# Graph attention and experts on one core: six slots for gathered rows, and VectorE's weights ahead of the last block's additions

## The chip, the cores and the metric

The kernel runs on one core of a Trainium2 chip. The metric is the device time of one execution in microseconds (us), as the median of several runs; lower is better. The core's engines are TensorE (PE in the rows, PEld for its weight loads), VectorE (DVE), ScalarE (ACT), GpSimd (POOL) and SyncE (SP). SyncE and ScalarE queue plain transfers, and GpSimd the gathers and scatters by an index list.

## What is computed

One layer over a graph of 6250 nodes of 256 features and 206250 edges sorted by target: a normalisation, graph attention with four heads, a linear attention over all nodes, their sum with the input, and a mixture of eight experts of which each node takes two. The part that matters here is the graph attention:

```python
e = jax.nn.leaky_relu(a_src[src] + a_dst[dst], NEG_SLOPE)
emax = jax.lax.stop_gradient(jax.ops.segment_max(e, dst, num_segments=N))
ex = jnp.exp(e - emax[dst])
denom = jax.ops.segment_sum(ex, dst, num_segments=N)
alpha = ex / denom[dst]
msg = h[src] * alpha[:, :, None]
out = jax.ops.segment_sum(msg, dst, num_segments=N)
```

The kernel subtracts a bound of the maximum that it knows per target node, keeps sums of `ex` and of `h * ex` side by side (65 columns a head), and divides at the end.

## The kernel before

The first 80 us or so make a table in memory with one row of 264 numbers a node (`node_table`: four heads of 64 features and a one, then the source's four logit parts). Then a loop runs over 403 blocks (`BLOCKS`) of 512 edges; edge j of four (`SUB`) on each of 128 partitions. The edges are sorted, so a block's targets lie in at most two windows of 32 nodes.

Every engine has its own copy of the loop over n, and they meet only at semaphores. For one block:

- GpSimd, `body` at L1243: four gathers (L1246), 128 table rows each, into slot `n % SL` of `rows`. From block SL on it first waits for `block_ps`, TensorE's sums of the block that had the slot.
- VectorE, `prepare(n + 3)` (L1662 on): the 0/1 mask of which edge goes to which of 32 window nodes (L1668) and the targets' numbers `dsel` (L1664 to L1667).
- TensorE, `turn` (L1418) transposes the mask into `ps_s`; ScalarE, `mask_copy` (L1308), copies it out; TensorE, `node_logits` (L1422), multiplies it with `dsel` so that each edge has its target's logit.
- VectorE, `logits(n)` (L1676 to L1678); ScalarE, the exponential (L1312), into a corner of `ps_p`; VectorE, `weigh(n)` (L1684): mask times exponential, 512 columns, into one of two buffers `wts`. It waits for `ex_ready` and, since there are two buffers, for the sums of block n-2.
- TensorE, L1436: 16 products, four sub-blocks by four heads, each with 32 columns of weights and 65 of rows; a product of this type is recorded as two MATMUL and two LDWEIGHTS, so 32 of each. Head h fills partitions 32h to 32h+31 of `ps_p`. The last one counts `block_ps`.
- VectorE, `accumulate(n)` (L1687 to L1692): two additions of `ps_p` into the sums in `acc`, after the wait for `block_ps`; it counts `block_done`.

TensorE's order in a block is: `node_logits(n+1)`, wait for the logits of n, `turn(n+2)`, wait for the weights of n and for `block_done` of block n-2, the sums of n, and then what else the block index assigns to it. VectorE's order is in `body` (L1698):

```python
logits(n, s)
if not isinstance(n, int) or n >= 1:
    accumulate(n - 1, (s + 3) % SL)
weigh(n, s)
if ahead == 3 or n + 3 < BLOCKS:
    prepare(n + 3, s + 3)
```

Beside the block's own work, tables by n hand out other stages: projections of the linear attention (blocks 4 to 55), its keys and queries (up to about block 150), then rounds that close the nodes whose edges are all done, and 28 tiles of experts (`carried`), whose weights SyncE loads. SENDS gives GpSimd four scatters (L334) after the gathers in a few late blocks. After block 402 comes a tail stage with the other expert tiles, some 300 us, which the change does not touch.

`carve` lays buffers out in `region`, 14400 numbers a partition. `under` reuses its start for what only the first stage needs: the table rows, weights, and `att` and `tmp`.

Of the kernel before, what the change touches and what calls it, by code (L numbers as in the profile page):

```python
# [22 lines left out]
DIM = 256  # L23
TILES = -(-N_NODES // P)
# [12 lines left out]
SUB = 4  # L37
# [3 lines left out]
ACC_C = N_PAD // WIN + 1  # L41
REGION = 14400
WINDOWS = -(-N_NODES // WIN)
# [756 lines left out]
def main_stage(nc, g):  # L800
# [11 lines left out]
    TAIL = 120 * HC  # L812
    SL = 4
    XG = 7
# [9 lines left out]
    FREE_FROM = C0 + C_STEP * (X_GROUPS - 1) + BASE_AT + XG + 2  # L824
    FREE_FROM += (-FREE_FROM) % SL
    CARRY_AT, CARRY_STEP = BLOCKS - 146, 5
# [44 lines left out]
    wts = carve(2, SUB * G_HEADS, WIN).rearrange("p s (j h) w -> p s j h w", h=G_HEADS)  # L871
    over_rows = used[0]
    rel = carve((BLOCKS + 1) * SUB)
    lg = carve(2, SUB, G_HEADS)
# [82 lines left out]
    assert TURNED_X <= TAIL  # L957
    att = under(2, DIM)
    tmp = under(1, DIM)[:, 0, :]

# [21 lines left out]
    with ExitStack() as ctx:  # L982
# [25 lines left out]
        self_done = sem("self_done")  # L1008
        h_ps, h_ready, w_mean, k_seen = sem("h_ps"), sem("h_ready"), sem("w_mean"), sem("k_seen")
        xT_in = [sem(f"xT_in{i}") for i in range(XT)]  # L1010
# [17 lines left out]
        base_out = sem("base_out")  # L1028
        kmax_ready, kmax_T, kdiag, kmax_ps = sem("kmax_ready"), sem("kmax_T"), sem("kdiag"), sem("kmax_ps")
        kv_loaded = [sem(f"kv_loaded{i}") for i in range(2)]  # L1030
# [232 lines left out]
        def _(act):  # L1263
# [52 lines left out]
            def projections(n):  # L1316

                a = n - A0
                if 0 <= a < TILES:
                    act.wait_ge(scales, X_GROUPS + 1)  # L1320
                    if a >= XR:
                        act.wait_ge(a_base, a - XR + 1)
                    act.activation(xr[:, a % XR, :], x_all[:, a, :], ACT.Identity,
                                   bias=r_bias[:, a:a + 1], scale=un_scale[:, a:a + 1]).then_inc(a_xr, 1)
                a = n - A0 - 2
                if 0 <= a < TILES:
                    act.wait_ge(a_qkv_ps, a + 1)
                    if a >= 2:
                        act.wait_ge(qkv_out[a % 2], 16 * (a // 2))
                        act.wait_ge(k_seen, a - 1)  # L1330
                    act.activation(qkv[:, a % 2, 0:3 * HID], ps_x[2 + a % 2][:, 0:3 * HID], ACT.Copy,
                                   scale=r_scale[:, a:a + 1]).then_inc(a_qkv, 1)
# [50 lines left out]
        def _(pe):  # L1383
# [72 lines left out]
            def keys(n):  # L1456
                if n == K0:
                    pe.wait_ge(kmax_ready, 1)
                    pe.transpose(ps_x[0][:, 0:P], kmb[:, :], ident[:, :]).then_inc(kmax_T, 1)
                elif n == K0 + 2:  # L1460
                    pe.wait_ge(kdiag, 1)
                    pe.matmul(ps_x[1][:, 0:HID], ones[:, :], cmat[:, :], start=True, stop=True).then_inc(kmax_ps, 1)
# [71 lines left out]
        def _(dve):  # L1534
# [163 lines left out]
            def body(n, s, ahead=3):  # L1698
                logits(n, s)
                if not isinstance(n, int) or n >= 1:  # L1700
                    accumulate(n - 1, (s + 3) % SL)
                weigh(n, s)
                if ahead == 3 or n + 3 < BLOCKS:
                    prepare(n + 3, s + 3)
# [5 lines left out]
            def projections(n):  # L1710
                a = n - A0 - 1
# [29 lines left out]
                if 0 <= a < TILES:  # L1741
# [5 lines left out]
                    else:  # L1747
                        own.do(dve.tensor_tensor(kmb[r, :], kmb[r, :], k, ALU.max))
                    dve.sem_inc(k_seen, 1)
                    if a == TILES - 1:  # L1750
                        own.do(dve.tensor_tensor(kmb[0:N_MEM, :], kmb[0:N_MEM, :], mem_k[:, :], ALU.max))
                        own.do(dve.memset(mem_v[:, HID:HID + 4], 1.0))
                        dve.sem_inc(kmax_ready, 1)

# [741 lines left out]
```

## Time and profile before

| | us |
|---|---|
| median of 3 runs | 2904.91 |
| lowest, highest | 2902.52, 2906.09 |
| the profiled execution | 2903.52 |
| its span, first to last instruction | 2901.8 |

The span is what the rows divide; 1.7 us lie around it. A group's row names line, engine and operation, the tiles out<-in, then busy time and the mean of one, and then the engine's idle time just before them with what ended it. "remote" as a releaser is a semaphore event whose instruction the view does not name; "issue" is an engine that waited for nothing that is shown. A timeline's row has start and length, and in brackets the idle time before it. The ends of matmuls are modelled.

### The profile page before, as it was taken

The numbers are of one execution on the slowest core, as the hardware profiler recorded it, in microseconds if no ns is written. First come the engines' busy times: TensorE is split into PE (matmuls) and PEld (weight loads), VectorE is DVE, ScalarE is ACT, GpSimd is POOL, SyncE is SP. The second block draws the span as 40 slices with busy tenths as digits, with TensorE's granted clock in tenths as the row PEclk, the third lists the DMA queues.
The fourth block names the chain that finished last, engine by engine and source line by source line (L and its number), as shares of the span: only waits on it lengthen the run. The fifth ranks groups of instructions, "written<-read, shape, count | busy, mean of one in ns | idle before, by whom it ended". The sixth has DMA issues, their size and how long they took to land. (4 is left out here: it accounts for less than half of the span.)

```text
span 2901.8 us, 56527 instructions
## 1 busy us (share of the span) xinstructions
PE 1662.0 (57%) x17359; PEld 1269.1 (44%) x17359; DVE 1538.4 (53%) x5813; ACT 689.0 (24%) x2083; POOL 1782.0 (61%) x1803
## 2 busy tenths in 40 slices
PE   6566664546666334444444456666666565557894
PEld 5334443434444223333333345554554454346783
DVE  5544445556666444544544645655565656453443
ACT  4222221112221122022122034224222332313220
POOL 1666666666666666666666666656656666655774
PEclk9665655655555555555555567777777677668997
DMA  9356555534454443365365466577556765547887
GB/s 298 109 162 166 163 159 150 174 97 123 121 156 116 118 128 103 109 179 150 109 180 149 128 198 213 163 212 214 173 173 200 211 186 158 150 122 219 247 231 208
DMA packets 317810, 480.53 MB, mean 166 GB/s; under 512 B 77670, under 2 KB 241592, under 8 KB 312892
## 3 DMA queue, kind: packets, MB, share of 16 engines
q0 software_dynamic: 90960, 237.28, 30.9%
q1 hardware_dynamic: 217420, 231.05, 25.7%
q10 hardware_dynamic: 9120, 8.49, 0.9%
q8 instruction: 143, 2.34, 0.3%
q14 instruction: 167, 1.37, 0.1%
HBM read 399.71 MB, written 110.47 MB: 176 GB/s over the span
## 5 line engine op out<-in xcount | busy, mean ns | idle before, releaser
L1246 POOL DMA_INDIRECT region<-node_table,src_idx x1612 | 1576.5, 978 | 923.9 <-remote 487.5
L1436 PE MATMUL ps_p<-region 128*32 128x65 f32 x12896 | 409.3, 293 | 787.6 <-DVE region L1684 610.5
L1436 PEld LDWEIGHTS ps_p<-region 128*32 128x32 f32 x12896 | 312.6, 153 | 895.3 <-DVE region L1684 687.9
L1692 DVE SCALAR_TENSOR_TENSOR acc<-ps_p,region,acc 128x65 f32 x806 | 193.2, 281 | 800.6 <-remote 745.0
L1312 ACT ACTIVATE ps_p<-region 128x16 f32<-128x16 f32 x403 | 75.3, 187 | 1042.6 <-issue 526.9
L1308 ACT ACTIVATE region<-ps_s 128x128 f32<-128x128 f32 x403 | 111.4, 276 | 818.2 <-PE ps_s L1418 370.3
L1684 DVE TENSOR_TENSOR region<-region,ps_p 128x512 f32<-128x512 f32 x403 | 273.4, 679 | 29.7 <-ACT ps_p L1312 17.4
L1418 PE MATMUL ps_s<-ident,region 128*128 128x128 f32 x403 | 169.8, 421 | 207.6 <-DVE region L1678 110.6
L1422 PEld LDWEIGHTS ps_s<-region 128*128 128x128 f32 x806 | 215.8, 294 | 72.4 <-issue 47.7
L1418 PEld LDWEIGHTS ps_s<-ident,region 128*128 128x128 f32 x403 | 105.0, 260 | 227.5 <-DVE region L1678 121.4
L1422 PE MATMUL ps_s<-region 128*128 128x32 f32 x806 | 190.3, 326 | 3.7 <-issue 3.5
L1452 PE MATMUL ps_x<-region 128*128 128x384 f32 x196 | 132.1, 825 | 0.0
L2372 PE MATMUL ps_eu<-region 128*128 128x256 f32 x448 | 114.0, 412 | 25.3 <-DVE region L2416 15.8
L1665 DVE SCALAR_TENSOR_TENSOR region<-drep,region 128x8 f32<-128x8 f32 x403 | 91.5, 227 | 65.3 <-DVE region L1664 48.9
L2307 POOL DMA_INDIRECT out_dram<-acc,rows_of x56 | 90.5, 1617 | 47.5 <-issue 37.5
L1668 DVE TENSOR_TENSOR region<-region 128x128 f32<-128x128 f32 x403 | 114.6, 284 | 0.0
L2372 PEld LDWEIGHTS ps_eu<-region 128*128 128x128 f32 x448 | 92.4, 209 | 42.9 <-DVE region L2416 17.4
L1664 DVE TENSOR_SCALAR region<-drep,region 128x8 f32 x403 | 95.9, 238 | 14.0 <-issue 10.7
L2384 PE MATMUL ps_ey<-region 128*128 128x256 f32 x448 | 101.3, 379 | 0.0
L1676 DVE TENSOR_TENSOR region<-region,ps_s 128x16 f32<-128x16 f32 x403 | 68.0, 169 | 60.0 <-issue 29.1
L2297 POOL DMA_INDIRECT acc<-y_rows,acc x70 | 70.4, 1006 | 36.6 <-issue 20.4
L2384 PEld LDWEIGHTS ps_ey<-region 128*128 128x128 f32 x448 | 83.0, 190 | 10.4
(370 smaller groups left out, 2666.6 us busy)
## 6 DMA issues: line engine op xcount, KB each, us to landing
region<-in_W_dram SPq DMA_DIRECT2D x84, 512.0 KB
expert_in<-run_rows SPq DMA_DIRECT2D x280, 130.0 KB
region<-node_table,src_idx POOLq DMA_INDIRECT x1612
acc<-in_W_dram SPq DMA_DIRECT2D x28, 512.0 KB
region<-expert_in SPq DMA_DIRECT2D x47, 260.0 KB
acc<-base_rows SPq DMA_DIRECT2D x13, 896.0 KB
qkv_rows<-region SPq DMA_DIRECT2D x49, 194.0 KB
run_rows<-acc SPq DMA_DIRECT2D x35, 260.0 KB
```

The source lines that it names most:

```text
L1246: pool.indirect_dma_start(out=rows[:, s, j, :], out_offset=None, in_=table[:, :], in_offset=bass.IndirectOffsetOnAxis(ap=src_idx[:, n * SU ...
L1308: act.activation(maskT[:, s % 2, :], ps_s[s % 2][:, 0:P], ACT.Copy).then_inc(maskT_ready, 1)
L1418: pe.transpose(ps_s[s % 2][:, 0:P], mask[:, s % SL].rearrange("p j w -> p (j w)"), ident[:, :]).then_inc(maskT_ps, 1)
L1422: pe.matmul(ps_s[s % 2][:, 2 * P:2 * P + SUB * 8], maskT[:, s % 2, :], dsel[:, s % SL].rearrange("p j c -> p (j c)"), start=True, stop=Tru ...
L1436: m = pe.matmul(ps_p[s % 2][h * WIN:(h + 1) * WIN, 0:HC], wts[:, s % 2, j, h, :], rows[:, s, j, h * HC:(h + 1) * HC], start=j == 0, stop=j ...
L1452: m = pe.matmul(ps_x[2 + a % 2][:, 0:3 * HID], xT_tiles[:, a % XT, c, :], w_q[:, c, :], start=c == 0, stop=c == KC - 1)
L1664: own.do(dve.tensor_scalar(t8[:, 0, :], drep[:, bass.ds(c, 1), :].squeeze(1), here[:, 0, at(n)], None, ALU.mult))
L1668: own.do(dve.tensor_tensor(mask[:, s % SL], bcast(rel[:, bass.ds(n * SUB, SUB)], 2, WIN), bcast(win, 1, SUB), ALU.is_equal))
L1684: dve.tensor_tensor(wts[:, s % 2], bcast(mask[:, s], 2, G_HEADS), bcast(ex_ps(s), 3, WIN), ALU.mult).then_inc(w_ready, 1)
L1692: m = dve.scalar_tensor_tensor(out=a, in0=ps_p[s % 2][:, 0:HC], scalar=here[:, k, at(n)], in1=a, op0=ALU.mult, op1=ALU.add)
L2372: m = pe.matmul(ps_u[2 * (n % 2) + f // 2][:, (f % 2) * MT:(f % 2 + 1) * MT], w1s[n % WS][:, c, f * P:(f + 1) * P], xeT[:, n % 2, c, :], s ...
L2384: m = pe.matmul(ps_y[n % 2][:, b * DIM:(b + 1) * DIM], hidT[:, n % 2, c, b * P:(b + 1) * P], w2s[n % WS][:, c, :], start=c == 0, stop=c == ...
```

## The change

It makes six slots of four (`SL = 6`), so GpSimd's first wait for a slot comes with block 6. `FREE_FROM`, a block index from which other work starts, was rounded up to a multiple of SL and now is to one of SUB, 4 in both cases. The slots take more of `region`, which grows to 17400, and `att` and `tmp` get places of their own instead of places under the slots. Two semaphores, `k_seen` and `kmax_ready`, become counts on top of two that are no longer used (`Since`). In VectorE's `body` the weights of block n now stand ahead of the additions of block n-1.

```diff
-REGION = 14400
+REGION = 17400
...
-    SL = 4
+    SL = 6
...
-    FREE_FROM += (-FREE_FROM) % SL
+    FREE_FROM += (-FREE_FROM) % SUB
...
+    att, tmp = carve(2, DIM), carve(DIM)
...
-    att = under(2, DIM)
-    tmp = under(1, DIM)[:, 0, :]
...
-        h_ps, h_ready, w_mean, k_seen = sem("h_ps"), sem("h_ready"), sem("w_mean"), sem("k_seen")
+        h_ps, h_ready, w_mean = sem("h_ps"), sem("h_ready"), sem("w_mean")
+        k_seen = Since(h_ps, TILES)
...
-        kmax_ready, kmax_T, kdiag, kmax_ps = sem("kmax_ready"), sem("kmax_T"), sem("kdiag"), sem("kmax_ps")
+        kmax_ready, kmax_T, kdiag, kmax_ps = Since(dlog, 1), sem("kmax_T"), sem("kdiag"), sem("kmax_ps")
...
             def body(n, s, ahead=3):
                 logits(n, s)
+                weigh(n, s)
                 if not isinstance(n, int) or n >= 1:
-                    accumulate(n - 1, (s + 3) % SL)
-                weigh(n, s)
+                    accumulate(n - 1, (s + SL - 1) % SL)
                 if ahead == 3 or n + 3 < BLOCKS:
                     prepare(n + 3, s + 3)
```

VectorE's queue in one of the first blocks, with its waits, before:

```order
L1678 TENSOR_TENSOR region<-region,ps_s 128x16 [waits dve_steps]
L1687 TENSOR_LOAD region
L1687 ISA x2
L1692 ISA [waits block_done,block_ps]
L1692 SCALAR_TENSOR_TENSOR acc<-ps_p,region,acc 128x65
L1692 ISA
L1692 SCALAR_TENSOR_TENSOR acc<-ps_p,region,acc 128x65
L1684 TENSOR_TENSOR region<-region,ps_p 128x512 [waits block_ps,ex_ready]
L1663 TENSOR_LOAD region
```

and in the changed kernel, same place:

```order
L1678 TENSOR_TENSOR region<-region,ps_s 128x16 [waits dve_steps]
L1684 TENSOR_TENSOR region<-region,ps_p 128x512 [waits block_ps,ex_ready]
L1687 TENSOR_LOAD region
L1687 ISA x2
L1692 ISA [waits block_done,block_ps]
L1692 SCALAR_TENSOR_TENSOR acc<-ps_p,region,acc 128x65
L1692 ISA
L1692 SCALAR_TENSOR_TENSOR acc<-ps_p,region,acc 128x65
L1663 TENSOR_LOAD region
```

The weights (L1684) moved from behind the additions to ahead of them; their own wait for `block_ps` is for the block two back.

GpSimd's queue at the start of the loop, before:

```order
L1246 DMA region<-node_table,src_idx 128x264 [waits table_out1,table_out0,src_in,sd_ready,mix_loads]
L1246 DMA region<-node_table,src_idx 128x264 x15
L1246 DMA region<-node_table,src_idx 128x264 [waits block_ps]
L1246 DMA region<-node_table,src_idx 128x264 x3
L1246 DMA region<-node_table,src_idx 128x264 [waits block_ps]
```

and in the changed kernel:

```order
L1246 DMA region<-node_table,src_idx 128x264 [waits table_out1,table_out0,src_in,sd_ready,mix_loads]
L1246 DMA region<-node_table,src_idx 128x264 x23
L1246 DMA region<-node_table,src_idx 128x264 [waits block_ps]
L1246 DMA region<-node_table,src_idx 128x264 x3
L1246 DMA region<-node_table,src_idx 128x264 [waits block_ps]
```

The first wait for a slot moved from the 17th gather to the 25th; from there on every fourth gather waits, as before. The queues of the other engines are in the same order as before.

## Rows read from the trace of the kernel before

**Rows 1.** The page: engines' busy time, and the clock granted in 40 slices.

```profile
PE 1662.0 (57%) x17359; PEld 1269.1 (44%) x17359; DVE 1538.4 (53%) x5813; ACT 689.0 (24%) x2083; POOL 1782.0 (61%) x1803
...
PEclk9665655655555555555555567777777677668997
```

**Rows 2.** The page: the costliest groups, busy time, and idle time before them.

```profile
L1246 POOL DMA_INDIRECT region<-node_table,src_idx x1612 | 1576.5, 978 | 923.9 <-remote 487.5
...
L1692 DVE SCALAR_TENSOR_TENSOR acc<-ps_p,region,acc 128x65 f32 x806 | 193.2, 281 | 800.6 <-remote 745.0
```

**Rows 3.** Line L1692: idle time ended by each releaser, us and times.

```profile
  remote: 745.0, 332
```

**Rows 4.** Timeline of a light block: start, length, instruction, idle time before it.

```profile
1049.78 0.95 POOL L1246 DMA_INDIRECT region<-node_table,src_idx  x1 [0.30 <-issue]
1051.89 0.28 ACT L1308 ACTIVATE region<-ps_s 128x128 f32<-128x128 f32 x1 [2.82 <-remote]
1051.93 0.48 DVE L1692 SCALAR_TENSOR_TENSOR acc<-ps_p,region,acc 128x65 f32 x2 [3.18 <-remote]
1052.06 0.95 POOL L1246 DMA_INDIRECT region<-node_table,src_idx  x1 [1.32 <-remote]
...
1052.33 0.68 DVE L1684 TENSOR_TENSOR region<-region,ps_p 128x512 f32<-128x512 f32 x1
...
1053.06 1.10 PE L1436 MATMUL ps_p<-region 128*32 128x65 f32 x32 [3.78 <-DVE region L1684]
...
1054.62 0.17 DVE L1678 TENSOR_TENSOR region<-region,ps_s 128x16 f32<-128x16 f32 x1
1054.82 0.19 ACT L1312 ACTIVATE ps_p<-region 128x16 f32<-128x16 f32 x1 [0.73 <-DVE region L1678]
...
1055.82 0.95 POOL L1246 DMA_INDIRECT region<-node_table,src_idx  x1 [0.30 <-issue]
1057.88 0.28 ACT L1308 ACTIVATE region<-ps_s 128x128 f32<-128x128 f32 x1 [2.87 <-remote]
1058.04 0.95 POOL L1246 DMA_INDIRECT region<-node_table,src_idx  x1 [1.26 <-remote]
```

**Rows 5.** Timeline of the last blocks, after the last gather.

```profile
2598.08 0.48 DVE L1692 SCALAR_TENSOR_TENSOR acc<-ps_p,region,acc 128x65 f32 x2 [0.65 <-issue]
...
2599.21 1.10 PE L1436 MATMUL ps_p<-region 128*32 128x65 f32 x32 [1.88 <-DVE region L1684]
...
2600.48 0.48 DVE L1692 SCALAR_TENSOR_TENSOR acc<-ps_p,region,acc 128x65 f32 x2 [0.83 <-PE ps_p L1436]
```

**Rows 6.** Timeline of a block whose sums come late.

```profile
1711.97 0.95 POOL L1246 DMA_INDIRECT region<-node_table,src_idx  x1 [0.30 <-issue]
...
1713.09 1.10 PE L1436 MATMUL ps_p<-region 128*32 128x65 f32 x32
...
1714.49 0.95 POOL L1246 DMA_INDIRECT region<-node_table,src_idx  x1 [1.57 <-PE ps_p L1436]
```

**Rows 7.** Timeline where four scatters follow four gathers.

```profile
2475.74 0.95 POOL L1246 DMA_INDIRECT region<-node_table,src_idx  x1 [1.87 <-remote]
...
2476.74 0.66 PE L1436 MATMUL ps_p<-region 128*32 128x65 f32 x32 [1.67 <-DVE region L1684]
...
2484.62 1.64 POOL L334 DMA_INDIRECT expert_in<-acc  x1 [0.30 <-issue]
...
2485.93 0.17 DVE L1676 TENSOR_TENSOR region<-region,ps_s 128x16 f32<-128x16 f32 x1 [0.22 <-issue]
```

**Rows 8.** Timeline right behind it: TensorE's next block of sums.

```profile
2488.31 0.66 PE L1436 MATMUL ps_p<-region 128*32 128x65 f32 x16 [1.40 <-DVE region L1684]
...
2489.98 0.37 PE L1436 MATMUL ps_p<-region 128*32 128x65 f32 x2 [1.01 <-issue]
```

**Rows 9.** Lines, L1246: count, lowest/middle/highest ns, first and last start.

```profile
L1246 POOL DMA_INDIRECT region<-node_table,src_idx x1612: 947/953/2774, 80.4 to 2590.9; - x180
```

**Rows 10.** Windows: us; busy of PE, PEld, DVE, ACT, POOL; PEclk, DMA share, GB/s.

```profile
2594.00:2603.00 9.00, 4.25 (x99) 3.15 (x99) 5.48 (x18) 0.74 (x4) 0.00 (x0) 0.50 0.09 31
```

More of the change, by code:

```diff
@@ L1329, in projections @@
                         act.wait_ge(qkv_out[a % 2], 16 * (a // 2))
-                        act.wait_ge(k_seen, a - 1)
+                        k_seen.wait(act, a - 1)
                     act.activation(qkv[:, a % 2, 0:3 * HID], ps_x[2 + a % 2][:, 0:3 * HID], ACT.Copy,
@@ L1457, in keys @@
                 if n == K0:
-                    pe.wait_ge(kmax_ready, 1)
+                    kmax_ready.wait(pe, 1)
                     pe.transpose(ps_x[0][:, 0:P], kmb[:, :], ident[:, :]).then_inc(kmax_T, 1)
@@ L1748, in projections @@
                         own.do(dve.tensor_tensor(kmb[r, :], kmb[r, :], k, ALU.max))
-                    dve.sem_inc(k_seen, 1)
+                    dve.sem_inc(k_seen.sem, 1)
                     if a == TILES - 1:
@@ L1752, in projections @@
                         own.do(dve.memset(mem_v[:, HID:HID + 4], 1.0))
-                        dve.sem_inc(kmax_ready, 1)
+                        dve.sem_inc(kmax_ready.sem, 1)
             def keys(n):
```

## The prediction

> **What bounds the kernel now.** I read the page's busy line first: no engine is full. TensorE is busy 57% of the span, VectorE 53%, GpSimd 61%, and most of the span TensorE holds the lower of its two clocks (1.2 GHz, a granted clock of 0.5) [rows 1]. So the loop over the 403 edge blocks is held by waits, and the groups by line say which: GpSimd issues 1612 gathers, four a block, and waits 487.5 us for something called "remote" before them; VectorE waits 745.0 us before its additions (L1692) [rows 2], in 332 of 806 cases [rows 3]. The timeline of one light block shows both waits ending together. GpSimd issues a gather in 0.95 us with a gap of 0.30 ahead of each; after the fourth, at 1050.73, it stops. At 1051.89 ScalarE's copy of a mask starts, at 1051.93 VectorE's additions, at 1052.06 GpSimd's next gather [rows 4]. All three wait for TensorE, and the next block repeats it: the fourth gather starts at 1055.82, the next run at 1058.04.
>
> The block's time is then 4 x (0.95 + 0.30) = 5.0 us of gathers and a pause that is 1.32 - 0.30 = 1.02 us longer than the gap inside a run (0.96 in the next block): 6.0 us. There is a second loop of the same length. From the additions at 1051.93 VectorE goes to the weights (L1684, 1052.33), TensorE's sums (L1436) are recorded from 1053.06, and are seen as done at about 1057.9. Which of the loops binds decides the forecast. The sums have 1.10 us of recorded work but take 4.8 us to be seen. Three places say why:
> - Late in the program, with no gather left, sums recorded at 2599.21 are followed by their additions at 2600.48: 1.27 us, at the same lower clock [rows 5, 10].
> - Where other work had made the sums late (1713.09, after the fourth gather had started at 1711.97 and ended at 1712.92), they were seen at 1714.49: 1.4 us, and 1.57 us after the last gather's end [rows 6].
> - Where four scatters follow the four gathers without a pause (first gather 2475.74, last of the eight 2484.62), the sums recorded at 2476.74 were not seen until VectorE went on at 2485.93, 9.2 us later [rows 7].
>
> So the sums are not slow in themselves. While GpSimd issues gathers, TensorE's completed work does not come out; it comes 1.1 to 1.6 us after GpSimd stops. GpSimd, for its part, stops only because it waits for that. The two take turns, and a block costs the sum of both: 5.0 + 1.0. I take this reading: the gathers hold the sums up, the pause is what the sums need.
>
> **The change part by part.**
> *Six slots.* The first wait for a slot moves from gather 17 to gather 25, so GpSimd makes two pauses fewer, worth 2 x 1.0 = 2 us, and it ends two blocks further ahead. Those two blocks come out of the tail: without gathers a block takes 2600.48 - 2598.08 = 2.4 us [rows 5], and up to the 6.0 of above where other work stands in it; I take 3.5, nearer to the row, so 2 x 3.5 = 7 us. Net +5 us. GpSimd is never short of finished downstream work in the light blocks, it always waits at the last slot, so more slots alone free nothing.
> *The order on VectorE.* The weights of block n+1 no longer stand behind the additions of block n, which wait for TensorE. TensorE then gets the sums of n+1 some 2 us before those of n are seen: the logits of n+1 end at 1054.79 and the exponential at 1055.01 [rows 4], so with L1684's 0.68 us the weights are there by 1055.7, and those of n are seen at about 1057.9. As `wts` has two buffers, no more than two blocks can be queued. What it buys under the reading above: of the 1.02 us of each pause part lies behind the moment of release (from 1051.89 to the next gather at 1052.06, 0.17 us, and the time until that gather's work bites, at most its gap of 0.30). Today TensorE has no sums to do then, the next come 1.2 us later; with the new order it has. Bounds: 0.17 us a block if only the visible part counts, 1.02 if the pause goes altogether. I take 0.30, near the lower end, because the first of these is what the rows show and the second needs the sums to run under gathers, which rows 7 speak against. It applies to 403 - 6 = 397 blocks: 119 us; with the bounds 67 and 405.
> *What it costs.* VectorE now waits for ScalarE's exponential: from the end of the logits (1054.79) to that of ACT's row (1055.01) 0.22 us a block. It lies in the wait before the additions in 332 blocks and in the open in 71: 71 x 0.22 = 16 us at most; in such blocks the earlier weights may gain as much, so I count 0 and keep 16 for the upper end.
> *Nothing.* The reserved space for `att` and `tmp`, the wider region, and the two semaphores that are now counts on older ones change no instruction and no wait's moment; FREE_FROM stays the same multiple of 4. The later block_done hurts nobody: TensorE asks for the additions of block n-2 before the sums of n, and these are done a block before.
> *Sum:* against the profiled execution's 2903.5 us: -119 + 5 = -114, so 2789.5; the median of the runs is 1.4 higher, so **2791 us**, with 2740 to 2850 as this case's own range.
>
> **The rivals.**
> *Full decoupling.* If the sums can run under the gathers once they are queued early, the pause goes: 397 x 1.02 = 405 us, 2503 us. For it: TensorE would have 5 us per block for 1.1 us of recorded work. Against it rows 7, and that the release came 1.1 to 1.6 us after the last gather whether the sums were recorded 3 us before that gather or after it. In between lies a pause that releases two blocks at once, half of the pauses: 2904.9 - 200 = 2705.
> The Trainium skill, "SBUF — State Buffer" (SBUF: two separate sides), says TensorE has ports of its own and never waits on anyone. By that rule the gathers can't hold the sums, and the full gain would come; the trace's 9.2 us speak against it.
> *Nothing gained.* TensorE may not take in a second block of sums. In the stretch after rows 7 its sums, recorded from 2488.31, went in as 16 matmuls and then one to three at a time from 2489.98 on [rows 8], as if a queue were full with the block ahead of it. Then n+1's sums are not ready at the release, each pause stays 1.02 us, and the drain's +5 is met by a few late blocks that gain: 2900 to 2910.
> The Trainium skill, "TensorE: Matmul & The Clock Gate" (Part 2, Step-by-step), gives a reorder window of 64; a block has 32 matmuls and 32 weight loads, which would be just that. By it the outcome would be this rival's.
> *Slower.* No gain in the pauses, and VectorE's wait for the exponential in the open in the 71 blocks where the additions do not wait: +16, drain +5: 2926 us. It decides if the additions' waits shrink below 0.22 us in more blocks than now; in all 403 it would be +89.
>
> **How the numbers follow.** The forecast 0.42; two blocks a pause or decoupling 0.16; nothing gained 0.26; slower 0.16. The measurement tells 0.2% (6 us) from no change. Faster takes 0.42 + 0.16 and 0.06 of "nothing gained", which has small gains in it: 0.64. Same 0.18, slower 0.18. The range reaches down to 2700, which leaves out most of decoupling (0.09), and up to 2912, which leaves out the slower case but its edge (0.11).
>
> **What the new profile would show.** The gather's own 0.95 + 0.30 must stay. If I am right, the sums of n+1 are recorded before the additions of n, the pause between runs of four falls from 1.3 to about 1.0 us, GpSimd's wait "remote" from 487.5 to about 370 us, and the last gather starts near 2470 and not at 2590.9 [rows 9]. Right about turns but wrong about the gain: the pause stays at 1.3. Wrong altogether: no pause, runs of many gathers, and the additions waiting little. A slower kernel would show a new idle time before L1684 with ScalarE as its releaser and no shorter pause.

## The result: slower by 0.5%, and the profile after

| | before | changed |
|---|---|---|
| median of 10 runs each, us | 2905.5 | 2918.79 |
| ratio, 95% interval | | 1.0048 (1.0038 to 1.0057) |
| span of the profiled execution, us | 2901.8 | 2916.3 |
| first additions (L1692) start | 105.2 | 116.7 |
| last gather (L1246) starts | 2590.9 | 2596.0 |
| last additions start | 2603.1 | 2618.8 |

The forecast was 2791 us with a range up to 2912: wrong in sign and outside the range. Six places of the page of the changed kernel answer to [rows 1, 2].

```profile
PE 1775.4 (61%) x17359; PEld 1318.0 (45%) x17359; DVE 1604.4 (55%) x5813; ACT 688.9 (24%) x2083; POOL 1775.5 (61%) x1803
...
PEclk9666565655566555555555566677777777678997
...
L1246 POOL DMA_INDIRECT region<-node_table,src_idx x1612 | 1570.5, 974 | 935.4 <-remote 493.6
L1436 PE MATMUL ps_p<-region 128*32 128x65 f32 x12896 | 503.9, 293 | 374.2 <-issue 245.1
...
L1692 DVE SCALAR_TENSOR_TENSOR acc<-ps_p,region,acc 128x65 f32 x806 | 192.9, 281 | 410.7 <-remote 376.0
L1684 DVE TENSOR_TENSOR region<-region,ps_p 128x512 f32<-128x512 f32 x403 | 277.1, 688 | 195.8 <-ACT ps_p L1312 115.8
```

VectorE's wait before the additions fell from 745.0 to 376.0 us, and TensorE's idle time before the sums from 787.6 us (the page's row of that line before) to 374.2. Both are just what the new order was to do. GpSimd's wait is what pays, and it did not move: 493.6 us for 487.5. The idle time in the middle of the machine became other idle time. Before the weights there are now 115.8 us of waiting for ScalarE, where there were 17.4: the sign that the prediction gave for a slower kernel.

A light block at the same moment as [rows 4], from the changed kernel's timeline:

```profile
1048.91 0.69 DVE L1684 TENSOR_TENSOR region<-region,ps_p 128x512 f32<-128x512 f32 x1 [0.25 <-ACT ps_p L1312]
...
1049.66 1.07 PE L1436 MATMUL ps_p<-region 128*32 128x65 f32 x26 [0.47 <-issue]
1049.75 0.95 POOL L1246 DMA_INDIRECT region<-node_table,src_idx  x1 [0.30 <-issue]
1050.96 0.13 PEld L1436 LDWEIGHTS ps_p<-region 128*32 128x32 f32 x1 [0.47 <-issue]
1051.66 0.49 PE L1436 MATMUL ps_p<-region 128*32 128x65 f32 x6 [0.93 <-issue]
...
1051.81 0.48 DVE L1692 SCALAR_TENSOR_TENSOR acc<-ps_p,region,acc 128x65 f32 x2 [2.21 <-remote]
1051.93 0.95 POOL L1246 DMA_INDIRECT region<-node_table,src_idx  x1 [1.23 <-remote]
...
1057.77 0.48 DVE L1692 SCALAR_TENSOR_TENSOR acc<-ps_p,region,acc 128x65 f32 x2 [2.21 <-remote]
1057.89 0.95 POOL L1246 DMA_INDIRECT region<-node_table,src_idx  x1 [1.24 <-remote]
```

The weights stand ahead of the additions, and the next block's sums are handed to TensorE at 1049.66, 2.1 us before those of the block ahead are seen (1051.81). But 26 of their 32 MATMUL go in and then the queue stands; the last six go in at 1051.66, with the release. That block's own additions follow at 1057.77, one whole turn later. The pause is 1.23 us for 1.32. Having the work queued early buys nothing here: the results still come out once a turn, 1.1 us after the last gather has ended (1050.70 to 1051.81).

Most of what was lost stands at the very start. The additions of block 0 are 11.5 us later than before, and from there to block 275 the distance between the same blocks of the two traces stays between 10.0 and 15.2 us (11.1 at block 275); it is 15.7 at the last additions. The changed kernel's timeline of these first blocks:

```profile
99.63 1.09 PE L1436 MATMUL ps_p<-region 128*32 128x65 f32 x32 [0.47 <-DVE region L1684]
...
102.53 0.43 PE L1436 MATMUL ps_p<-region 128*32 128x65 f32 x5 [0.47 <-DVE region L1684]
...
103.85 0.27 PE L1436 MATMUL ps_p<-region 128*32 128x65 f32 x1 [0.88 <-issue]
...
105.28 0.27 PE L1436 MATMUL ps_p<-region 128*32 128x65 f32 x1 [1.17 <-issue]
...
107.37 0.27 PE L1436 MATMUL ps_p<-region 128*32 128x65 f32 x1 [1.81 <-issue]
...
112.68 0.95 POOL L1246 DMA_INDIRECT region<-node_table,src_idx  x1 [0.30 <-issue]
...
116.49 0.68 PE L1436 MATMUL ps_p<-region 128*32 128x65 f32 x14 [0.44 <-issue]
...
116.71 0.48 DVE L1692 SCALAR_TENSOR_TENSOR acc<-ps_p,region,acc 128x65 f32 x2 [14.23 <-remote]
116.83 0.95 POOL L1246 DMA_INDIRECT region<-node_table,src_idx  x1 [3.19 <-remote]
```

The sums of block 0 are handed over at 99.63, as they were before (99.24). With six slots GpSimd issues 24 gathers without a stop, to 113.6, and in all that time TensorE's queue takes one more MATMUL every 0.7 to 2.1 us. Block 0's result is seen at 116.71, 3.1 us after the last gather has ended; before the change it was 2.0 us (last of 16 gathers to 103.19, additions at 105.20). Eight gathers more at 1.25 us are 10 us, the longer pause is 1.1 us, and together they delay everything behind them once.

The drain at the end costs nothing: from the additions of block 396 to those of block 402 it is 27.9 us before and 26.2 us in the changed kernel.

### The profile page after: what moved, and what is told of

It is laid out like the page before. It is cut to its first block and busy times, and to the rows that moved or that the text cites. A ratio compares the mean times of both kernels' runs of the same rounds, so it can differ in the third digit from the quotient of the medians.

```text
span 2916.3 us, 56528 instructions
## 1 busy us (share of the span) xinstructions
PE 1775.4 (61%) x17359; PEld 1318.0 (45%) x17359; DVE 1604.4 (55%) x5813; ACT 688.9 (24%) x2083; POOL 1775.5 (61%) x1803
## 5 line engine op out<-in xcount | busy, mean ns | idle before, releaser
L1246 POOL DMA_INDIRECT region<-node_table,src_idx x1612 | 1570.5, 974 | 935.4 <-remote 493.6
L1436 PE MATMUL ps_p<-region 128*32 128x65 f32 x12896 | 503.9, 293 | 374.2 <-issue 245.1
L1436 PEld LDWEIGHTS ps_p<-region 128*32 128x32 f32 x12896 | 353.6, 150 | 530.6 <-issue 352.5
L1692 DVE SCALAR_TENSOR_TENSOR acc<-ps_p,region,acc 128x65 f32 x806 | 192.9, 281 | 410.7 <-remote 376.0
L1684 DVE TENSOR_TENSOR region<-region,ps_p 128x512 f32<-128x512 f32 x403 | 277.1, 688 | 195.8 <-ACT ps_p L1312 115.8
L1418 PEld LDWEIGHTS ps_s<-ident,region 128*128 128x128 f32 x403 | 88.5, 220 | 488.3 <-DVE region L1678 263.3
L1665 DVE SCALAR_TENSOR_TENSOR region<-drep,region 128x8 f32<-128x8 f32 x403 | 101.4, 252 | 65.5 <-DVE region L1664 48.3
L1507 PE MATMUL ps_x<-mmat,qT 128*128 128x256 f32 x98 | 52.1, 624 | 81.9 <-issue 42.0
```

What stands on the lines that cost most here:

```text
L1246: pool.indirect_dma_start(out=rows[:, s, j, :], out_offset=None, in_=table[:, :], in_offset=bass.IndirectOffsetOnAxis(ap=src_idx[:, n * SU ...
L1418: pe.transpose(ps_s[s % 2][:, 0:P], mask[:, s % SL].rearrange("p j w -> p (j w)"), ident[:, :]).then_inc(maskT_ps, 1)
L1436: m = pe.matmul(ps_p[s % 2][h * WIN:(h + 1) * WIN, 0:HC], wts[:, s % 2, j, h, :], rows[:, s, j, h * HC:(h + 1) * HC], start=j == 0, stop=j ...
L1665: own.do(dve.scalar_tensor_tensor(out=t8[:, 1, :], in0=drep[:, bass.ds(c + 1, 1), :].squeeze(1), scalar=here[:, 1, at(n)], in1=t8[:, 0, :] ...
L1684: dve.tensor_tensor(wts[:, s % 2], bcast(mask[:, s], 2, G_HEADS), bcast(ex_ps(s), 3, WIN), ALU.mult).then_inc(w_ready, 1)
L1692: m = dve.scalar_tensor_tensor(out=a, in0=ps_p[s % 2][:, 0:HC], scalar=here[:, k, at(n)], in1=a, op0=ALU.mult, op1=ALU.add)
```

## The experiments

Ratios are to the kernel before on the same chip; a ratio without an interval is from one run. The chips differ: the kernel before took 2904 us on one and 2937 to 2941 us on three others. So the times that the expectations give, which start from 2904 us, are compared as ratios.

### Where the loss is

**Six slots alone, and the order alone.** The first is the changed kernel with the old order in VectorE's `body`, the second is the kernel before with the new one:

```diff
 logits(n, s)
+weigh(n, s)
 if not isinstance(n, int) or n >= 1:
     accumulate(n - 1, (s + 3) % SL)
-weigh(n, s)
```

> Six slots, VectorE's order as in the kernel before. The changed kernel's last gather starts 5.0 us later than before (2596.0 for 2590.9) and its last addition 15.7 us later, so 10.6 us of the loss lie behind the last gather. Theory 'drain': six slots leave two more blocks without gathers at the end, and these carry other work, 5 us each; this kernel then shows nearly all of the loss: 2914 to 2919 us, ratio 1.003 to 1.005. Rival 'order': the loss comes from VectorE's order, which lets the additions wait behind the weights: this kernel then stands at 2905 us or, with two pauses fewer, at 2903.

> Four slots as before, only VectorE's weights ahead of the last block's additions. Theory 'drain': 2903 to 2909 us, ratio within 0.2% of 1, last gather within 5 us of 2590.9. Rival 'order': 2914 to 2919 us. What I forecast blind for the order was 2786 us; the changed kernel's own trace already speaks against it.

Measured: six slots alone 1.0033 (1.0021 to 1.0046), first additions at 116.8 us; the order alone 0.9997 (0.9988 to 1.0006), first additions at 106.4. The loss goes with the slots. I had expected it at the end, from two more blocks there without gathers; the first additions say that it is at the start, and the stretch from the last gather to the last additions is only longer because GpSimd is two blocks further ahead. That reading needed a run of its own.

**Six slots with the waits of four,** once with each order of VectorE:

```diff
-if not isinstance(n, int) or n >= SL:
-    pool.wait_ge(block_ps, n - (SL - 1))
+if n >= 4:
+    pool.wait_ge(block_ps, n - 3)
```

> The changed kernel, but GpSimd waits as with four slots: from block 4 on for the sums of the block four back. In the traces the first additions stand at 105.2 us before and at 116.7 us in the changed kernel, and the distance stays at 10.6 to 13 us for the next 275 blocks. Theory 'start': what six slots cost is the eight more gathers ahead of GpSimd's first pause, in which the sums of block 0 do not come out; with this wait the first additions come back to 105 to 106.5 us and the time to the kernel before, ratio 0.998 to 1.002. Rival 'slots': something else in the six slots (the larger region, the counts on other semaphores, the two blocks more at the end) costs it, and the ratio stays at 1.003 to 1.005.

> Six slots with GpSimd's waits of four, and VectorE's order as in the kernel before. The kernel with the new order had 1.0015 (1.0006 to 1.0024), and in its trace the distance to the kernel before grows from -0.3 us at block 275 to 7.5 at block 301 and 2.8 at block 303, where ScalarE's exponential stands behind a copy that waits, and the additions now stand behind the weights. Theory 'order in the late blocks': without it the ratio is 0.9995 to 1.0005 and no such step stands there. Rival 'slots': the larger region or the semaphores cost it, and the ratio stays at 1.0010 to 1.0020.

Measured: new order 1.0015 (1.0006 to 1.0024), old order 0.9998 (0.9989 to 1.0007); first additions at 105.7 and 106.6 us. With the old order the slots, the larger region and the semaphores cost nothing once GpSimd waits as with four. These waits take back the lead at the end as well as at the start, so the ratio alone does not tell the two apart; the traces do. Between six slots alone and six slots with the waits of four, both in the old order and on chips of nearly the same speed (2941 and 2940 us for the kernel before), the same block's additions are 10.2 us apart at block 0, 10.7 at block 275 and 8.8 at the last. So the start accounts for what the slots cost. With the new order 0.15% is left. In its trace the distance to the kernel before grows from -0.3 us at block 275 to 7.5 at block 301, and 2.8 stay at block 303. The place:

```profile
1949.49 0.17 DVE L1678 TENSOR_TENSOR region<-region,ps_s 128x16 f32<-128x16 f32 x1
...
1951.99 0.39 ACT L412 ACTIVATE acc<-ps_x 128x260 f32<-128x260 f32 x1 [5.25 <-DMA run_rows<-acc]
1952.28 2.97 ACT L374 ACTIVATE acc<-acc,w_self 128x65 f32<-128x65 f32 x12
...
1955.15 0.17 ACT L1312 ACTIVATE ps_p<-region 128x16 f32<-128x16 f32 x1
1955.35 0.69 DVE L1684 TENSOR_TENSOR region<-region,ps_p 128x512 f32<-128x512 f32 x1 [5.69 <-issue]
1956.18 0.48 DVE L1692 SCALAR_TENSOR_TENSOR acc<-ps_p,region,acc 128x65 f32 x2
```

The logits end at 1949.66. ScalarE has other work ahead of the exponential, a copy that waits and twelve activations that close nodes, and comes to it at 1955.15. The weights wait 5.69 us, and now the additions wait behind them, although the sums they need are out: GpSimd's gather, which waits for sums, starts at 1951.23. In the kernel before the additions of this block started at 1950.32, ahead of the weights. But this place doesn't account for the 0.15%: the distance is back to 0.1 us at the last additions, in a run that took 2904.66 us where the median of the kernel's runs is 2908.62. Where the 0.15% lies is open, and so is whether it is one: the order with four slots showed none of it (0.9997), and the two intervals just touch.

**Fewer gathers ahead.** The kernel before with GpSimd three blocks ahead (`if n >= 3: pool.wait_ge(block_ps, n - 2)`), and two.

> The kernel before, but GpSimd waits from block 3 on for the sums of the block three back, so that it uses its slots as if they were three. Theory 'start': the first pause comes four gathers (5.0 us) earlier, the first additions at about 101 us in place of 105.2 or 106.4, and the rest keeps its distance: 4 to 5 us less, ratio 0.9980 to 0.9990. Rival 'lead needed': blocks in which other work makes the sums late now stop GpSimd longer, and the ratio is 1.000 to 1.010.

> The kernel before, with GpSimd only two blocks ahead. Theory 'start': another 5 us off the front, less what the logits of block 0 allow, which end at about 98 us: first additions at 99 to 101 us, 5 to 7 us less in all, ratio 0.9975 to 0.9985, if the rows of the next block have landed when the logits need them. A gather's last rows land about 3 us after its start, and the logits of block n+1 stand about 2.3 us after the release that lets block n+2 be gathered; in the block before them the fourth gather starts 2.2 us ahead of that release. Rival 'lead needed': VectorE waits for rows in some of the blocks and every late block costs more: ratio 1.00 to 1.03.

Measured: three blocks 0.9992 (0.9983 to 1.0001), first additions at 102.4 us; two blocks 1.0304 (1.0290 to 1.0318), first additions at 101.9. With three the front is 2.8 us shorter and 3.8 us are left at the last block, of the size expected and within the noise of the times. Its first blocks show what GpSimd's stop is worth to TensorE:

```profile
97.83 1.01 POOL L1246 DMA_INDIRECT region<-node_table,src_idx  x1 [0.30 <-issue]
...
99.92 1.10 PE L1436 MATMUL ps_p<-region 128*32 128x65 f32 x32 [0.46 <-DVE region L1684]
...
101.32 0.95 POOL L1246 DMA_INDIRECT region<-node_table,src_idx  x1 [2.48 <-PE ps_p L1436]
```

With GpSimd stopped since 98.84, sums handed over at 99.92 release it at 101.32, 1.4 us later; the same sums take 17.1 us in the changed kernel. With two blocks the rival came true, and by more than a small cost: the loss grows through the program, 6.5 us at block 75, 28 at 275, 79 at 396. I take it that every block in which something is late now stops GpSimd, but did not try which.

### What the pause is

**Half and twice the products.** `for j in range(2)` in the loop of L1436, and each product issued twice.

> The kernel before with only 8 of the 16 products in a block's sums (sub-blocks 2 and 3 are left out of the sums; everything else is done). Theory 'work in the pause': TensorE works on its queue only while GpSimd issues no gather, so the pause is as long as the queued work; 16 products have 1.10 us in the record, 8 have 0.55, and 399 pauses shorten by 0.55 us: 2904 - 219 = 2685 us, the pause falls from 1.3 to about 0.75 us. Rival 'fixed delay': whatever is queued comes out about 1.1 us after GpSimd stops, and the time stays at 2895 to 2905 us. Rival 'VectorE's loop' (additions, weights, sums, seen): as the first, since 0.5 us goes from that loop too, but then GpSimd's pause would be 0.75 and the sums would be seen 4.2 us after they are recorded.

> The kernel before with each of the 16 products done twice (its sums are twice as large in numerator and denominator alike). 1.10 us more recorded work on TensorE a block. Halving the products took only 0.12 us off a block, so it is open whether the pause is work. Theory 'TensorE works only in what the gathers leave': the pause grows by at least 1.1 us, 1.15 to 1.2 of the kernel before. Rival 'fixed delay': the time grows by 0.1 to 0.2 us a block, ratio 1.01 to 1.03.

Measured: 0.985 with half, 1.071 with twice the products. Half takes 0.11 us off a block, twice adds 0.52. Neither theory holds: the pause does not follow the work (0.55 us less and 1.10 us more), nor is it fixed. With half the products 112 of 397 runs of four follow without a pause, and 108 pauses are over 1.8 us (21 and 21 before), so that the mean stays. With twice the products the timeline shows how TensorE gets on:

```profile
1055.63 1.52 PE L1437 MATMUL ps_p<-region 128*32 128x65 f32 x46 [0.45 <-DVE region L1685]
...
1057.45 0.46 PE L1437 MATMUL ps_p<-region 128*32 128x65 f32 x4 [0.29 <-issue]
...
1058.40 0.95 POOL L1246 DMA_INDIRECT region<-node_table,src_idx  x1 [0.30 <-issue]
1058.90 0.37 PE L1437 MATMUL ps_p<-region 128*32 128x65 f32 x2 [0.99 <-issue]
...
1059.63 0.27 PE L1437 MATMUL ps_p<-region 128*32 128x65 f32 x1 [0.36 <-issue]
...
1060.33 0.65 PE L1437 MATMUL ps_p<-region 128*32 128x65 f32 x11 [0.43 <-issue]
...
1061.25 0.95 POOL L1246 DMA_INDIRECT region<-node_table,src_idx  x1 [1.89 <-PE ps_p L1437]
```

46 of 64 go in at full pace, then seven between 1057.45 and 1059.9. The last gather ends at 1059.35; 1.0 us later, at 1060.33, the other eleven go in at once. So in this block there is a delay of about 1 us from the end of the last gather until TensorE is at pace, and what had not gone in by then comes on top. The delay isn't a constant of its own: with nothing left of GpSimd's gathers, the changed kernel's first pause has MATMUL still going in one or two at a time at 114.37, 115.08 and 115.79, and the other 14 only at 116.49, 2.9 us after the end of 24 gathers. What sets its length no run shows.

**A stop in mid-run,** by a wait of GpSimd for its own second gather:

```diff
 for j in range(SUB):
+    if j == 2:
+        pool.wait_ge(gathered[s], 64 * (n // SL) + 32)
```

> The kernel before, but GpSimd waits between a block's second and third gather until the second has landed. A gather lands about 2.8 us after its start in the trace of before (1052.06 to 1054.86), so GpSimd idles about 1.9 us there. Theory 'work in the pause': any stop of GpSimd lets TensorE work; the sums finish in this one and the wait for a slot at the block's end is gone: period 4 x 0.95 + 3 x 0.30 + 1.95 = 6.65 us in place of 6.05 in light blocks, +240 us: 3145 us. Rival 'end of the run': the sums come out only after the fourth gather, so both stops stand: period 7.7 us, 3550 us.

Measured: 1.140. The first theory's event came (below: next to nothing is left of the wait for a slot, 1.8 us "remote"), at a higher price, since a landing takes longer than I had assumed: 1007.6 us over 403 waits are 2.5 us each and not 1.95.

```profile
L1248 POOL DMA_INDIRECT region<-node_table,src_idx x1612: 947/953/2493, 80.1 to 3043.0; - x180
its engine sat idle before it (us, times) until:
  DMA region<-node_table,src_idx: 1007.6, 403
  issue: 366.3, 1202
  DMA node_table<-region: 7.9, 1
  remote: 1.8, 6
```

Any stop serves TensorE, then; it need not be at the end of a block. GpSimd just has to make one per block.

**Three gathers a block,** and 12 products: `for j in range(3)` in both loops, with the counts to match.

> The kernel before with three gathers a block in place of four, and 12 products in place of 16 (the fourth sub-block is left out of the sums, its logits and weights are still computed from old rows). Theory 'turns': a block is 3 x 1.25 us of gathers and a pause of about the same 1.0 us beyond the gap: 4.8 us in place of 6.05 in light blocks, 0.83 to 0.86 of the kernel before. Rival 'VectorE's and TensorE's own loop of 6 us': its steps (additions, weights, sums seen) are the same, so a block stays at 5.7 us or more, ratio 0.95 to 1.

Measured: 0.855. The first theory: a gather less a block takes 426 us off, 1.06 us a block, although VectorE's steps are the same. TensorE's 12 products for 16 can't be the reason: leaving out eight of them gave 0.11 us a block. The gathers and one stop are the block's time.

**Thin rows and plain transfers.** A gather that brings 16 numbers a row from block 4 on (`c` is 16 there, and `thin` is the table seen as rows of 16), and a transfer without an index list that brings whole rows:

```diff
-out=rows[:, s, j, :], out_offset=None, in_=table[:, :],
+out=rows[:, s, j, 0:c], out_offset=None, in_=table[:, :] if n < SL else thin,
```

```diff
-pool.indirect_dma_start(
-    out=rows[:, s, j, :], out_offset=None, in_=table[:, :],
-    in_offset=bass.IndirectOffsetOnAxis(ap=src_idx[:, n * SUB + j:n * SUB + j + 1], axis=0),
-).then_inc(gathered[s], 16)
+t = (n * SUB + j) % 48
+pool.dma_start(rows[:, s, j, :], table[t * P:(t + 1) * P, :]).then_inc(gathered[s], 16)
```

> The kernel before, but from block 4 on a gather brings 16 numbers a row in place of 264 (from wrong places of the same table; the output is not the reference's, and all other work stays). The instruction on GpSimd stays, the data that it moves nearly goes. In the traces so far the time from the first of a block's products to the release fits 0.7 us + 1.04 x (time in which a gather instruction runs) + 0.3 to 0.5 x (time in which gathered rows are being moved). Theory 'both hold TensorE up': without the moved rows the release comes about 0.9 us earlier, the pause falls from 1.3 to about 0.4 us and the kernel to about 0.88 of the one before. Rival 'the instruction alone': the pause and the time stay within 1%.

> The kernel before with each gather replaced by GpSimd issuing one plain transfer of 128 whole rows of the table, so that the same bytes move into the same slots (wrong rows, so the output is not the reference's). Theory 'the index list': a plain transfer holds TensorE's results less or not at all; the pause of 1.3 us and VectorE's wait before the additions go, and what is left of a block is the longer of GpSimd's four issues and the loops of the other engines, 0.6 to 0.85 of the kernel before. Rival 'any issue by GpSimd': four issues of about 1 us and a pause as before, ratio 0.95 to 1.02.

Measured: thin rows 0.9997, plain transfers 0.831. What the gathers move has no part in the pause, though the queue moved 34.6 MB instead of 237.3; my fit of the traces, which gave it 0.3 to 0.5, had taken a coincidence for a cause. With the same bytes sent by plain transfers GpSimd waits for something else:

```profile
L1247 POOL DMA_DIRECT2D region<-node_table x1612 | 857.1, 539 | 1177.3 <-PE ps_p L1434 1128.8
```

```profile
1053.06 1.09 PE L1434 MATMUL ps_p<-region 128*32 128x65 f32 x32 [1.26 <-DVE region L1682]
...
1054.48 2.12 POOL L1247 DMA_DIRECT2D region<-node_table  x4 [4.31 <-PE ps_p L1434]
```

The sums handed over at 1053.06 release GpSimd at 1054.48; four transfers take it 2.12 us, and it then waits 4.31 us for the other engines. The loop of VectorE, ScalarE and TensorE sets the time now, at 5.2 us a block (additions at 563.96 us in block 100 and at 2143.16 in block 402). How far this clears plain transfers has a limit that the trace shows. GpSimd waited 373 times between blocks 8 and 399; in 331 of them no transfer ran between the handing over of the sums and the release, so the sums met no transfers at all. In the other 42 up to 0.58 us of transfers ran in that time, and the release still came after 1.42 us (0.99 where a block's sums are recorded as 0.66 us and not as 1.09). In the kernel before, sums with 0.6 to 1.0 us of gathers behind them were seen after 2.65 us (middle of 12), and with 2.5 to 3.5 us, the usual case, after 5.05 us. So short transfers delay nothing where gathers of about the same length do. The 0.831 also holds that four issues are shorter, 2.12 us for 5.0. Whether a long run of plain transfers would hold TensorE no run shows, nor what the index list and TensorE share in the chip.

**One stop for two blocks,** from the changed kernel, and the same with one wide product a sub-block (128 columns of weights, 260 of rows; the exponential then stands behind column 300 of `ps_p`):

```diff
-if not isinstance(n, int) or n >= SL:
-    pool.wait_ge(block_ps, n - (SL - 1))
+if n >= SL and n % 2 == 0:
+    pool.wait_ge(block_ps, n + 1 - (SL - 1))
```

> The changed kernel (six slots, weights first), but GpSimd waits for a slot only ahead of even blocks, for both slots at once: eight gathers in a row, then one pause. Theory 'TensorE works only in what the gathers leave': the pause is twice as long, since the sums of two blocks must come out in it: the time stays within 1.5% of the kernel before. Rival 'fixed delay', which my forecast had as two blocks a pause: both blocks' sums come out 1.3 us after the eighth gather, and half of the pauses go: about 200 us less, ratio 0.93. Rival 'chain': the second block's logits and weights can only be made in the pause, which is then 3.4 us or more: ratio 1.04 to 1.08.

> The kernel with one wait for two blocks (ratio 1.068, median pause 3.06 us after eight gathers), but each sub-block's four products of 32 weight columns by 65 are one product of 128 weight columns by 260. The columns that stream through TensorE are as many (4 x 65), the instructions a block are 8 MATMUL and 8 LDWEIGHTS in place of 32 and 32. Only heads' first columns are then summed rightly; additions are left as they were, so the output is wrong for three of four heads. Theory 'TensorE's queue is full with one block': in that kernel's trace the second block's products go in one every 0.7 us until the first block's are done, then 27 at once; with 16 entries a block both blocks' products stand in the queue, come out together, and the pause falls from 3.1 to 1.3 to 2.0 us a pair: 200 to 340 us less, ratio 0.95 to 1.0. Rival 'chain': the second block's results need the first's, and the pause stays at 2.8 to 3.1 us, ratio 1.05 to 1.07.

Measured: 1.0683 (1.0659 to 1.0707), with a middle pause of 3.06 us, and 1.050 with the wide products, pause 2.29 us. For the first:

```profile
1245.91 1.09 PE L1436 MATMUL ps_p<-region 128*32 128x65 f32 x32 [0.47 <-issue]
...
1249.24 0.95 POOL L1246 DMA_INDIRECT region<-node_table,src_idx  x1 [0.30 <-issue]
...
1249.74 0.43 PE L1436 MATMUL ps_p<-region 128*32 128x65 f32 x4 [0.46 <-DVE region L1684]
...
1251.82 1.08 PE L1436 MATMUL ps_p<-region 128*32 128x65 f32 x27 [1.10 <-issue]
...
1253.17 0.95 POOL L1246 DMA_INDIRECT region<-node_table,src_idx  x1 [2.98 <-PE ps_p L1436]
```

The second block's products were ready at 1249.74 and stuck behind the first block's: 5 of 32 went in before 1251.82, and the other 27 in one piece with the first block's release, 1.6 us after the gathers' end. Their own result came 1.35 us after that, and only then GpSimd went on. So two blocks come out one behind the other, and the time matches the rival "chain", but in this place by the queue and not by the logits. The Trainium skill, "TensorE: Matmul & The Clock Gate" (Part 2, Step-by-step), gives a reorder window of 64; here the queue holds one block of 32 and 32 and little more, which agrees.

The wide products don't settle whether the queue was the reason: I had called their work equal, but one block's are recorded as 3.50 us, for 1.10, as if the four products of 32 columns had been running beside each other. With three times the work the pause still was shorter, and 32 of 199 runs of eight followed without one. They show something else, in the first two blocks of that trace:

```profile
99.13 3.58 PE L1435 MATMUL ps_p<-region 128*128 128x260 f32 x8 [0.47 <-DVE region L1683]
...
102.83 1.92 PE L1435 MATMUL ps_p<-region 128*128 128x260 f32 x8
102.86 0.48 DVE L1691 SCALAR_TENSOR_TENSOR acc<-ps_p,region,acc 128x65 f32 x2 [0.87 <-PE ps_p L1435]
103.40 0.96 POOL L1246 DMA_INDIRECT region<-node_table,src_idx  x1 [0.30 <-issue]
...
116.20 0.48 DVE L1691 SCALAR_TENSOR_TENSOR acc<-ps_p,region,acc 128x65 f32 x2 [3.46 <-remote]
```

Block 0's sums, handed over at 99.13, are seen 3.7 us later, which is their recorded work, in the midst of 24 gathers in a row. With the narrow products and the same one stop for two blocks block 0's additions start at 117.06. So gathers don't hold up every result of TensorE, and block 0 needs no pause if its products are wide. Single transposes pass too: in the changed kernel one recorded from 98.69 is copied by ScalarE at 99.20 under a gather that began at 98.85. But the wide products of block 1, handed over at 102.83 right behind, are seen only at 116.20, 3.1 us after the last gather has ended (113.18), although all eight had gone in. How much work TensorE gets through under gathers, and whether the number of instructions, their width or their sum decides, was not tried.

## Why the prediction was wrong, step by step

- **What bounds the kernel** was right for these sums: gathers and TensorE's results take turns, and a block is 5.0 us of gathers and one stop. Three gathers, the stop in mid-run and the plain transfers bear it out, each from another side. As a statement on all of TensorE's work it went too far, as block 0 with wide products shows. The loop through VectorE is 5.2 us by itself (plain transfers), and hidden.
- **One of its three proofs was misread.** The 9.2 us of [rows 7] are not a wait for the sums. Between 2476.74 and 2485.93 VectorE waited for ScalarE's sixteen activations (L374, from 2480.21) and then did two operations of a round (L470 and L471, from 2484.18), and TensorE had gone on to eight MATMUL of another stage at 2477.33. When the sums came out there the trace does not say. The next block carries the reading: its sums, from 2488.31, go in piecemeal through gathers and scatters, and GpSimd is released at 2499.19, 2.7 us after the last scatter has ended.
- **The order's gain failed.** Of each pause I took 0.30 us, 119 us in all, because "with the new order it has" work at the release. The step assumed that TensorE uses every moment in which no gather runs, so that the 0.17 us from the release to the next gather counts. The order did bring the work to TensorE 2.1 us before the release, and the order alone measured 0.9997, nothing of 119 us; the light block's pause is 1.23 us for 1.32, and the sums that stood ready come out one whole turn later. That fits a delay of 1 us or more after each stop before TensorE is at pace, which a moment of 0.17 or 0.30 us can't cover. "Nothing gained", which had 0.26, was the outcome.
- **The 64-entry window** in that rival is what the light block shows (26 of 32 in, the last six only with the release). Whether it is what decided was not tested. The run with half the products leaves room for two blocks, but it has the old order, in which no second block is there to go in; half the products with the new order was not run.
- **The drain was mis-placed and mis-sized.** I gave six slots +5 us: 7 for the tail less 2 for two pauses. The tail cost nothing (26.2 us for 27.9 over the last six blocks), and the front 11.5 us: "two pauses fewer, worth 2 us" was the wrong sign. Block 0's narrow sums come out in the first pause; to take away the first two is to put ten us of gathers ahead of them. The waits of four slots gave it back.
- **The rival "slower"** came nearest in time (2926), and that is luck: it has no gain in the pauses, which is right, but its +16 us for the exponential and +5 for the drain are not what was lost. The additions do wait for the exponential, the usual 0.22 us hides, and even where ScalarE was over 5 us late (block 301) the time was made up by the end of that trace.
- **The range** ended at 2912 because the slots were priced low. With 11.5 for the front and nothing for the order the sum is 2903.5 + 11.5 + 1.4 = 2916, for 2918.79 measured.
- The Trainium skill, "SBUF — State Buffer" (SBUF: two separate sides), says that on the engines' side of that memory TensorE never waits on anyone. The prediction took it for a rule on all waits and drew full decoupling from it. It speaks of ports: the 17.1 us above, for 1.4 us when GpSimd has stopped, say that the sums are held, and no run here shows whether a port has a part in it.

## What to carry to other kernels

Ask of a pause what is done in it before taking it away: here GpSimd's stop was the time in which TensorE's sums came out, so more slots moved the first result back by the gathers that they let ahead, and nothing came of them later. Feeding an engine earlier helps only if it was short of input; its idle time before the sums halved here while the engine that sets the pace waited as long as before. Buffers beyond what the steady state needed were paid for once, at the start, and three blocks ahead did as well as four.

## What was not expected of the hardware

- While GpSimd issues gathers by an index list (0.95 us each, 0.30 apart), TensorE's queue, full of narrow products (128 by 32), takes one MATMUL every 0.7 to 2.1 us instead of 32 in 1.1, and their sums are seen up to 17.1 us after they are handed over. They come out 1.1 us after the last gather of four has ended, 2.0 us after the first 16, and 3.1 us after 24. Plain transfers of as many rows from the same engine (0.54 us each) did not delay sums that had up to 0.58 us of them behind them, and the bytes moved play no part (0.9997).
- The first block's sums as 8 wide MATMUL (128 by 128, 260 columns) were seen after 3.7 us in the midst of the same gathers, which is their recorded work; the second block's, right behind, only after 13.4 us.
- Four products that fill four different 32-column groups of TensorE are recorded as 1.10 us for 32 MATMUL; one product over all 128 columns and the four heads' 260 took 3.50 us a block.
